# The last level of an eight-level tree taken as nodes times pair sums and nodes times t times pair differences, and a new order in the last group

## The chip, the cores and the metric

The kernel runs on one core of one Trainium2 chip. The metric is the device time of one execution in microseconds (us). The profile is of one execution of its own; its times count from the start of its span. Five engines run their own instruction streams and meet at semaphores: TensorE (PE, with its weight loads as PEld), VectorE (DVE), ScalarE (ACT), GpSimd (POOL) and SyncE (SP), which issues DMAs.

## The reference

Three layers follow one another: a state-space token layer that makes 16 x 256 rows of 256 channels, a linear-attention block with a 256-1024-256 MLP, and a soft decision tree with residual. The change lies in the tree. Cut to what matters, with x the normalised rows:

```python
q = x @ Wq.T
gate = sigmoid(q @ routers.T)                 # 255 nodes, breadth first
lp = ones(BT, 256)
for level in range(8):
    n = 2 ** level
    half = 256 // (2 * n)
    g = gate[:, n - 1:2 * n - 1]
    f = stack([1.0 - g, g], axis=-1)          # left, right
    lp = lp * broadcast(f[..., None], (BT, n, 2, half)).reshape(BT, 256)
ret = lp @ leaf_values
out = h + ret @ Wout_w.T + Wout_b
```

Each of the 128 nodes of the last level splits its probability p into p(1 - g) for an even leaf and pg for the odd leaf beside it. With g = (1 + t) / 2, where t is a tanh, the two leaves with rows E and O add p(E + O) / 2 + pt(O - E) / 2 to the result.

## The kernel before

The rows go in 8 groups of 512 (4 tiles of 128). All matrix products of the blocks run on PE in three passes of a split in two parts: an operand X is held as a high part Xh and a low part Xl (`three`, lines 333 to 338: h times h, l times h, h times l). So each product that depends on data needs a copy on ACT that makes the high part and a subtraction on DVE that makes the low part.

**Setup (0 to about 42 us).** Weights are loaded and combined on PE while DVE makes the tables of the token layer. `leafraw` (leaf values, channels in rows) is multiplied with `woutraw` into bank 5 (line 1721, fp32); ACT copies the result back to `leafraw` (line 690), so that from then on `leafraw[:, k, :]` holds the combined rows of leaves 128k to 128k + 127. The same bank arithmetic gives fc1's added bias (line 1727), which ACT copies at line 799 before PE starts on the tokens (line 1628). Later, in the token and attention stages, `leafraw` is split into `leafh` (ACT, line 853, with a factor 2^-8) and `leafl` (DVE, line 1316).

**Turns (about 190 to 443 us).** A turn of about 36.7 us runs the attention of one group, the MLP of the group before it and the tree of the group before that; there are seven. PE's order is written by hand (`turn` in the PE block). For the tree, `leaf_probabilities` on DVE builds the probabilities in two buffers in turn, `lpA` and `lpB`: level by level a right child (line 1400, th + 1 times the node) and a left child (line 1403, twice the node minus the right child). The eighth level writes 4 x 256 values to `lpB`. PE turns them (line 1655, eight transposes into banks 6 and 7), ACT makes `lTh` (line 862), DVE makes `lTl` (line 1351), and `rows_out` multiplies with `leafh`, `leafl`; DVE adds and stores (`finish`, line 1411).

**The last group (from about 443 us).** It is worked in two halves of 256 rows, half 0 and half 1, to shorten what nothing else can cover. The PE order at the end is: gate products of half 0, the leaf products of the group before, x4 transposes of half 1, gate products of half 1 (`last_gate(1)`), transposes of half 0's leaves (`last_lT(0)`, line 1939), leaf products of half 0 (`last_leaf(0)`, 12 matmuls), `last_lT(1)`, `last_leaf(1)` (12 matmuls). ACT takes two tanhs for each tile, one for each sign (`last_tanh`, line 995), then makes `lTh` of a half (`last_leaf_high`, lines 1002 and 1006). Half 0 uses `th` for these signs, half 1 uses a buffer of `r2`. DVE runs `last_tree` (lines 1554 and 1562, one instruction a level since both signs are there), `last_leaf_low` (lines 1569 and 1574) and `last_finish` (line 1581). `finish(LAST - 1)` (line 1411), which belongs to the group before, stands between them on DVE. Instructions of an engine run in the order in which they are written; waits on semaphores hold everything behind them on that engine.

Of the kernel before, what the change touches and what calls it, by code (L numbers as in the profile page):

```python
# [5 lines left out]
ALU = mybir.AluOpType  # L6
# [4 lines left out]
P = 128  # L11
B, H, N, L = 16, 256, 64, 256
D = L
# [22 lines left out]
TT = 4  # L36
# [8 lines left out]
STATS = {4: (7,), 5: (8,), 6: (9,), 7: (10, 11), 8: (12,), 9: (13,), 10: (14,), 11: (15,)}  # L45
LEVELS = 8
LEAVES = 256

# [3 lines left out]
DVE_U = DVE_POWERS + 4 + 4 + 4 + 5  # L52
DVE_W1 = DVE_U + 3
DVE_W2 = DVE_W1 + 2 + KD
# [7 lines left out]
def vit_tower(nc, logdt, inv_ar, a_im, b_ri, c_ri, n1g, n1b, qkvT, projT, proj_b, n2g, n2b, fc1T, fc1_b,  # L62
              fc2T, fc2_b, wq, routersT, leafT, woutT, wout_b, consts, out):
    with ExitStack() as ctx:
# [220 lines left out]
        def last_tiles(h):  # L285
            return slice(2 * h, 2 * h + 2)
# [181 lines left out]
        def _(pool):  # L468
# [151 lines left out]
            def last_out_bias(h):  # L620
                x = last_tiles(h)
                pool.wait_ge(zh1[h], CREDIT + 1)
                pool.wait_ge(x2T, CREDIT + GROUPS)
                pool.wait_ge(tree, CREDIT + 16 * LAST)
                if h == 1:
                    pool.wait_ge(ztr[0], CREDIT + LEVELS)
                pool.tensor_tensor(att[:, x, :], h1[:, x, :], woutbias[:, :].unsqueeze(1).to_broadcast([P, 2, D]),
                                   ALU.add).then_inc(zo1[h], 1)
# [8 lines left out]
        def _(act):  # L637
# [213 lines left out]
            act.activation(gateh[:, :, :], routraw[:, :, :], ACT.Copy).then_inc(act_set, 1)  # L851
            step(CHUNKS - FIRST + 1)
            act.activation(leafh[:, :, :], leafraw[:, :, :], ACT.Copy, scale=2.0 ** -LEVELS).then_inc(act_set, 1)
            for s in range(CHUNKS - FIRST + 2, SPREAD):
# [31 lines left out]
            def turn(it, a, m, f):  # L886
# [19 lines left out]
                if f:  # L906
                    act.wait_ge(gtmm, CREDIT + it - 1)
                    act.wait_ge(tree, CREDIT + 16 * (it - 2))
                    for b in range(2):
                        act.activation(th[:, 2 * b:2 * b + 2, :], bank(6 + b), ACT.Tanh, scale=0.5).then_inc(  # L910
                            thdone, 1)
# [53 lines left out]
            def tanh():  # L965
                act.wait_ge(gtmm, CREDIT + LAST)
                act.wait_ge(tree, CREDIT + 16 * (LAST - 1))
                for b in range(2):
                    act.activation(th[:, 2 * b:2 * b + 2, :], bank(6 + b), ACT.Tanh, scale=0.5).then_inc(thdone, 1)
# [17 lines left out]

            def last_tanh(h):
                act.wait_ge(zv4[h], CREDIT + 3)
                act.wait_ge(tree, CREDIT + 16 * LAST)  # L990
                act.wait_ge(h1done, CREDIT + 11 * LAST - 9)
                for t in range(2):
                    act.wait_ge(zgt[h], CREDIT + t + 1)
# [42 lines left out]
            last_x4_high(1)  # L1036
            last_tanh(1)
            last_leaf_high(0)
            last_leaf_high(1)
            last_store(0)  # L1040
# [4 lines left out]
        def _(dve):  # L1045
# [263 lines left out]

            step(CHUNKS - FIRST)  # L1310
            dve.wait_ge(act_set, 2)
            tt(projl[:, :, :], projraw[:, :, :], projh[:, :, :].bitcast(F32), ALU.subtract)
# [70 lines left out]
            def leaf_probabilities(g, first, last):  # L1383

                k = CREDIT + 16 * g
                if first == 0:
# [6 lines left out]
                for level in range(max(first, 1), last):  # L1394
                    n = 2 ** level
                    src, dst = ((lpA, lpB), (lpB, lpA))[level % 2 == 0]
                    pairs = dst[:, :, 0:2 * n].rearrange("p t (n s) -> p t n s", s=2)
# [148 lines left out]
            def last_tree(h, first, last):  # L1546
# [9 lines left out]
                for level in range(max(first, 1), last):  # L1556
# [3 lines left out]
                    nodes = src[:, 0:2 * n].unsqueeze(2).to_broadcast([P, 2 * n, 2])  # L1560
                    dve.wait_ge(done, CREDIT + level)
                    dve.scalar_tensor_tensor(pairs, signs[:, :, n - 1:2 * n - 1, :], 1.0, nodes,
                                             ALU.add, ALU.mult).then_inc(done, 1)
# [41 lines left out]
            last_tree(0, 4, LEVELS)  # L1605
            last_tree(1, 0, 5)
            last_leaf_low(0)
            last_tree(1, 5, LEVELS)
            finish(LAST - 1)
# [6 lines left out]
        def _(pe):  # L1616
# [34 lines left out]
            def transposes(src, b, done):  # L1651

                for k in range(KD):
                    for t in range(TT):
                        mm = pe.transpose(PS[:, b + k, t * P:(t + 1) * P], src[:, t, k * P:(k + 1) * P], ident)  # L1655
                mm.then_inc(done, 1)

            def y_transposes(s):
# [59 lines left out]
            pe.wait_ge(qkvld, 2)  # L1718
            for o in range(KD):
                for k in range(KD):  # L1720
                    mm = pe.matmul(PS[:, 5, o * D:(o + 1) * D], leafraw[:, k, o * P:(o + 1) * P], woutraw[:, k, :],
                                   start=k == 0, stop=k == KD - 1)
            mm.then_inc(pe_set, 1)
# [97 lines left out]
            def turn(it, a, m, f):  # L1821
# [43 lines left out]
                if f:  # L1865
                    pe.wait_ge(tree, CREDIT + 16 * (it - 1))
                    transposes(lpB, 6, lT)
                if m:
# [94 lines left out]
            def last_lT(h):  # L1963
                pe.wait_ge(ztr[h], CREDIT + LEVELS)
                last_transposes(lpB, h, zlT[h])

# [31 lines left out]
            last_fc2(12)  # L1998
            pe.wait_ge(tree, CREDIT + 16 * LAST)
            transposes(lpB, 6, lT)  # L2000
            last_fc2(13)
# [63 lines left out]
```

## Time and profile before

| | |
|---|---|
| median of 3 runs | 491.57 us (491.56 to 491.72) |
| the profiled execution's own time | 492.88 us |
| its span | 491.1 us |
| PE busy | 442.3 us (90%) |
| DVE busy | 346.6 us (71%) |
| ACT busy | 294.8 us (60%) |
| POOL busy | 191.5 us (39%) |

The span is what the profile covers; the profiled execution's own time holds 1.78 us around it. Busy shares are means over stages of different kinds: the setup, the tokens, the turns and the last group have different limits, and the stage that a change touches has to be read by itself.

### The profile page before, as it was taken

What the parts mean: (1) busy time and instruction counts of PE and PEld (TensorE: products, weight loads), DVE (VectorE), ACT (ScalarE), POOL (GpSimd) and SP (SyncE); (2) the same over time, 40 slices, a digit from 0 to 9 for tenths busy, and PEclk for the clock granted to TensorE, in tenths of its full rate; (3) what the DMA queues carried; (4) which work ended last, traced back from release to release, by engine and by line L of the source; (5) the groups of instructions that cost most, each with busy time, mean ns of one, the idle gap of its engine ahead of it and who ended that gap; (6) DMA issues with size and microseconds to landing.
All of it is one profiled execution on the core that took longest, in us unless ns stands there. A gap on an engine that the chain in (4) does not pass through costs nothing.

```text
span 491.1 us, 11436 instructions
## 1 busy us (share of the span) xinstructions
PE 442.3 (90%) x3881; PEld 404.0 (82%) x3881; DVE 346.6 (71%) x814; ACT 294.8 (60%) x617; POOL 191.5 (39%) x188
## 2 busy tenths in 40 slices
PE   0475778999999999999999999999999999998995
PEld 0165667887888898988998998998998998998994
DVE  4899996996877785546586486486486576574675
ACT  4734654889876776466366366366367367356551
POOL 0299997742432110515405405406406306306120
PEclk9965999999999999999999999999999999999995
DMA  4532668445352111001002002002002001001002
GB/s 129 185 137 71 177 175 223 109 111 157 101 119 89 63 44 35 31 1 44 1 2 85 0 0 85 0 0 85 0 0 85 0 0 43 0 0 45 1 1 85
DMA packets 39903, 30.95 MB, mean 63 GB/s; under 512 B 19520, under 2 KB 35264, under 8 KB 39872
## 3 DMA queue, kind: packets, MB, share of 16 engines
q1 hardware_dynamic: 28944, 27.48, 18.9%
q10 hardware_dynamic: 10928, 3.08, 2.7%
q8 instruction: 16, 0.26, 0.2%
q14 instruction: 15, 0.12, 0.1%
HBM read 17.97 MB, written 12.58 MB: 62 GB/s over the span
## 4 chain that ended last, share of the span: by engine, by line
PE 69%; DVE 12%; issue 6%; POOL 4%; ACT 4%; DMA 3%; SPq 1%; DVEq 0%; POOLq 0%; ACTq 0%
PE PS L336 19%; PE PS L338 18%; PE PS L337 18%; PE PS L1655 5%; PE PS L1697 3%; PE PS L1628 2%; POOL Wb L514 2%; DVE XY L1055 2%; DVE bst L1357 2%; DMA craw<-in_c_ri 1%; DMA aim<-in_a_im 1%; PE PS L1664 1%; PE PS L1780 1%; DVE gl L1380 1%; DVE PS L1055 1%
## 5 line engine op out<-in xcount | busy, mean ns | idle before, releaser
L867 ACT ACTIVATE PS<-PS,fc1bias 128x512 f32<-128x512 f32 x56 | 36.7, 655 | 76.3 <-PE PS L338 76.2
L336 PE MATMUL PS<-fc2h,gh 128*128 128x256 f32 x256 | 74.7, 292 | 3.7 <-DVE gl L1380 2.3
L567 POOL TENSOR_SCALAR pst<-mv 128x4 f32<-128x4 f32 x15 | 4.2, 282 | 179.4 <-DVE pst L1364 179.4
L338 PE MATMUL PS<-fc2l,gh 128*128 128x256 f32 x256 | 71.4, 279 | 0.0
L337 PE MATMUL PS<-fc2h,gl 128*128 128x256 f32 x256 | 71.3, 278 | 0.0
L1380 DVE TENSOR_TENSOR gl<-PS,gh 128x512 fp32r<-128x512 f32 x56 | 38.6, 690 | 37.8 <-ACT gh L870 35.1
L336 PEld LDWEIGHTS PS<-fc2h,gh 128*128 128x128 f32 x256 | 48.0, 188 | 9.0 <-DVE gl L1380 3.0
L336 PE MATMUL PS<-x2Th,fc1h 128*128 (+2 forms) x144 | 54.5, 378 | 0.0
L337 PE MATMUL PS<-x2Th,fc1l 128*128 (+2 forms) x144 | 53.0, 368 | 0.0
L338 PE MATMUL PS<-x2Tl,fc1h 128*128 (+2 forms) x144 | 52.9, 367 | 0.0
L337 PEld LDWEIGHTS PS<-fc2h,gl 128*128 128x128 f32 x256 | 48.2, 188 | 0.8
L338 PEld LDWEIGHTS PS<-fc2l,gh 128*128 128x128 f32 x256 | 48.1, 188 | 0.0
L1628 PE MATMUL PS<-M,Wa 128*64 128x64 f32 x480 | 32.0, 233 | 11.7 <-ACT Wa L717 4.3
L1628 PEld LDWEIGHTS PS<-M,Wa 128*64 128x64 f32 x480 | 29.8, 143 | 14.4 <-issue 9.6
L870 ACT ACTIVATE gh<-PS 128x512 fp32r<-128x512 f32 x56 | 33.5, 599 | 2.8
L1628 PE MATMUL PS<-M,Wb 128*64 128x64 f32 x480 | 31.5, 230 | 0.0
L338 PEld LDWEIGHTS PS<-x2Tl,fc1h 128*128 128x128 f32 x144 | 27.1, 189 | 4.7
L1628 PEld LDWEIGHTS PS<-M,Wb 128*64 128x64 f32 x480 | 29.8, 146 | 0.0
L336 PEld LDWEIGHTS PS<-x2Th,fc1h 128*128 128x128 f32 x144 | 27.2, 189 | 2.5
L337 PEld LDWEIGHTS PS<-x2Th,fc1l 128*128 128x128 f32 x144 | 27.2, 189 | 2.3
L514 POOL TENSOR_TENSOR Wa<-craw,U 128x768 f32<-128x768 f32 x16 | 26.0, 1623 | 3.4 <-DMA craw<-in_c_ri 1.5
L336 PE MATMUL PS<-qkvh,yh 128*128 128x512 f32 x64 | 26.4, 412 | 0.0
(256 smaller groups left out, 1412.9 us busy)
## 6 DMA issues: line engine op xcount, KB each, us to landing
h<-h_scratch SPq DMA_DIRECT2D x16, 256.0 KB, 3.4
q_scratch<-qe SPq DMA_DIRECT2D x16, 256.0 KB, 2.3
qf<-q_scratch SPq DMA_DIRECT2D x16, 256.0 KB, 3.0
out_tokens<-outb SPq DMA_DIRECT2D x14, 256.0 KB, 2.3
h_scratch<-tokev ACTq DMA_DIRECT2D x10, 256.0 KB, 3.1
craw<-in_c_ri SPq DMA_DIRECT2D x16, 128.0 KB, 2.5
craw<-in_c_ri SPq DMA_DIRECT2D x32, 64.0 KB, 2.4
h_scratch<-tokev SPq DMA_DIRECT2D x6, 256.0 KB, 2.8
```

The costliest lines, as they stand in the source:

```text
L336: pe.matmul(dst, ah, bh, start=start, stop=False, **kw)
L337: pe.matmul(dst, al, bh, start=False, stop=False, **kw)
L338: return pe.matmul(dst, ah, bl, start=False, stop=stop, **kw)
L514: pool.tensor_tensor(w[:, par, :, :, 1:ND].rearrange("p h c d -> p d h c"), c, u, ALU.mult).then_inc(wdone, 1)
L867: act.activation(bank(j % 2), bank(j % 2), ACT.Gelu, bias=fc1bias[:, j:j + 1]).then_inc(gact, 1)
L870: act.activation(gh[:, j % 2, :], bank(j % 2), ACT.Copy).then_inc(gact, 1)
L1055: link(dve.tensor_tensor(out_, a, b, op))
L1357: dve.bn_stats(bst[:, t, :], x[:, t, :]).then_inc(done, 1)
L1380: dve.tensor_tensor(gl[:, j % 2, :], bank(j % 2), gh[:, j % 2, :].bitcast(F32), ALU.subtract).then_inc(gldone, 1)
L1628: mm = pe.matmul(dst, w[:, par, i, :, :].rearrange("p c d -> p (c d)"), M[:, par, i, :, :].rearrange("p a e -> p (a e)"), start=x == 0, st ...
L1655: mm = pe.transpose(PS[:, b + k, t * P:(t + 1) * P], src[:, t, k * P:(k + 1) * P], ident)
L1697: mm = pe.matmul(PS[:, sums_bank(c), k * (P + 1):(k + 1) * (P + 1)], key, value, start=half == 0 and k == 0, stop=half == 1, skip_group_ch ...
```

## The change

The rows of the leaves are turned into pair sums and pair differences once, in the setup. PE's product at line 1721 is replaced by six: four that add the products of the even and of the odd leaves into the first half of bank 5 (the weights are every second column of `leafraw`), and two that give the odd leaves alone in its second half. DVE turns the odd rows into differences (2 x odd - sum) with one added instruction in the attention stage, and ACT's `leafh` waits for it.

The tree then stops at its 128 nodes (in `lpA`, after seven levels), and the last level is one product on DVE, t times the node, into the first 128 columns of `lpB`. The transposes take block k = 0 from `lpA` and block k = 1 from `lpB`. The number of transposes and of leaf products is as before. The semaphore `tree` counts 15 a group instead of 16. In the last group, ACT's tanhs of half 1 are cut in two, with `lTh` of half 0 between them, and DVE's tree of half 1 stands as a whole behind `lTl` of half 0; `last_lT` waits for level seven ahead of its first block and for level eight ahead of its second.

```diff
+TREE = 2 * LEVELS - 1
...
-DVE_W1 = DVE_U + 3
+DVE_W1 = DVE_U + 4
...
             step(CHUNKS - FIRST + 1)
+            act.wait_ge(dve_set, DVE_U + 1)
             act.activation(leafh[:, :, :], leafraw[:, :, :], ACT.Copy, scale=2.0 ** -LEVELS).then_inc(act_set, 1)
...
-            def last_tanh(h):
+            def last_tanh(h, tiles=range(2)):
                 act.wait_ge(zv4[h], CREDIT + 3)
-                act.wait_ge(tree, CREDIT + 16 * LAST)
+                act.wait_ge(tree, CREDIT + TREE * LAST)
                 act.wait_ge(h1done, CREDIT + 11 * LAST - 9)
-                for t in range(2):
+                for t in tiles:
...
             last_tanh(0)
             last_x4_high(1)
-            last_tanh(1)
+            last_tanh(1, (0,))
             last_leaf_high(0)
+            last_tanh(1, (1,))
             last_leaf_high(1)
...
             step(CHUNKS - FIRST)
+            link(dve.scalar_tensor_tensor(leafraw[:, 1, :], leafraw[:, 1, :], 2.0, leafraw[:, 0, :], ALU.mult,
+                                          ALU.subtract))
             dve.wait_ge(act_set, 2)
             tt(projl[:, :, :], projraw[:, :, :], projh[:, :, :].bitcast(F32), ALU.subtract)
...
                 for level in range(max(first, 1), last):
                     n = 2 ** level
+                    if level == LEVELS - 1:
+                        dve.wait_ge(tree, k + 2 * level)
+                        dve.tensor_tensor(lpB[:, :, 0:n], th[:, :, n - 1:2 * n - 1], lpA[:, :, 0:n],
+                                          ALU.mult).then_inc(tree, 1)
+                        continue
...
                     dve.wait_ge(done, CREDIT + level)
+                    if level == LEVELS - 1:
+                        dve.tensor_tensor(b[:, 0:2 * n].rearrange("p (t n) -> p t n", t=2),
+                                          signs[:, :, n - 1:2 * n - 1, 1],
+                                          a[:, 0:2 * n].rearrange("p (t n) -> p t n", t=2), ALU.mult).then_inc(done, 1)
+                        continue
...
             last_tree(0, 4, LEVELS)
-            last_tree(1, 0, 5)
             last_leaf_low(0)
-            last_tree(1, 5, LEVELS)
+            last_tree(1, 0, LEVELS)
             finish(LAST - 1)
...
+            def leaf_transposes():
+
+                for k, src in enumerate((lpA, lpB)):
+                    for t in range(TT):
+                        mm = pe.transpose(PS[:, 6 + k, t * P:(t + 1) * P], src[:, t, 0:P], ident)
+                mm.then_inc(lT, 1)
...
-            for o in range(KD):
+            for side in range(2):
                 for k in range(KD):
-                    mm = pe.matmul(PS[:, 5, o * D:(o + 1) * D], leafraw[:, k, o * P:(o + 1) * P], woutraw[:, k, :],
-                                   start=k == 0, stop=k == KD - 1)
+                    pe.matmul(PS[:, 5, 0:D], leafraw[:, k, side::2], woutraw[:, k, :],
+                              start=side == 0 and k == 0, stop=side == 1 and k == KD - 1)
+            for k in range(KD):
+                mm = pe.matmul(PS[:, 5, D:2 * D], leafraw[:, k, 1::2], woutraw[:, k, :], start=k == 0,
+                               stop=k == KD - 1)
             mm.then_inc(pe_set, 1)
...
                 if f:
-                    pe.wait_ge(tree, CREDIT + 16 * (it - 1))
-                    transposes(lpB, 6, lT)
+                    pe.wait_ge(tree, CREDIT + TREE * (it - 1))
+                    leaf_transposes()
...
             def last_lT(h):
-                pe.wait_ge(ztr[h], CREDIT + LEVELS)
-                last_transposes(lpB, h, zlT[h])
+                for k, leaves in enumerate((lpA, lpB)):
+                    pe.wait_ge(ztr[h], CREDIT + LEVELS - 1 + k)
+                    src = leaves[:, last_tiles(h), :].rearrange("p t x -> p (t x)")
+                    for t in range(2):
+                        mm = pe.transpose(last_turned(h, k)[:, t * P:(t + 1) * P], src[:, t * P:(t + 1) * P], ident)
+                    if h == 1 or k == KD - 1:
+                        mm.then_inc(zlT[h], 1)
```

Two places show the new order. On ACT, at the end of the program, before (`r_130` takes the tanhs of half 1, two for each tile; the first `lTh` row is half 0's, the second half 1's):

```order
L986 ACTIVATE x4Th<-PS 128x256 x2
L995 ACTIVATE r_130<-PS,pst_144 128x256 x4
L1002 ACTIVATE lTh<-PS 128x2x256
L1006 ACTIVATE lTh<-PS 128x256 x2
L1010 DMA out_tokens<-x_124 128x256 x2
```

and on ACT in the changed kernel:

```order
L988 ACTIVATE x4Th<-PS 128x256 x2
L997 ACTIVATE r_130<-PS,pst_144 128x256 x2
L1004 ACTIVATE lTh<-PS 128x2x256
L997 ACTIVATE r_130<-PS,pst_144 128x256 x2
L1008 ACTIVATE lTh<-PS 128x256 x2
L1012 DMA out_tokens<-x_124 128x256 x2
```

Half 0's `lTh` moved ahead of the two tanhs of half 1's second tile. On DVE, at the same place, before (`lpB<-th` is the last level of half 0's tree; the rows that read `r_130` are half 1's tree; the 128x2x256 row is half 0's `lTl`):

```order
L1562 SCALAR_TENSOR_TENSOR lpB<-th,lpA 128x512
L1554 TENSOR_SCALAR lpA<-r_130 128x4
L1562 SCALAR_TENSOR_TENSOR lpB<-r_130,lpA 128x8
L1562 SCALAR_TENSOR_TENSOR lpA<-r_130,lpB 128x16
L1562 SCALAR_TENSOR_TENSOR lpB<-r_130,lpA 128x32
L1562 SCALAR_TENSOR_TENSOR lpA<-r_130,lpB 128x64
L1569 TENSOR_TENSOR lTl<-PS,lTh 128x2x256
L1562 SCALAR_TENSOR_TENSOR lpB<-r_130,lpA 128x128
L1562 SCALAR_TENSOR_TENSOR lpA<-r_130,lpB 128x256
L1562 SCALAR_TENSOR_TENSOR lpB<-r_130,lpA 128x512
L1411 TENSOR_TENSOR outb<-PS,o_133 128x512 x2
L1574 TENSOR_TENSOR lTl<-PS,lTh 128x256 x2
```

and on DVE in the changed kernel:

```order
L1573 TENSOR_TENSOR lpB<-th,lpA 128x256
L1584 TENSOR_TENSOR lTl<-PS,lTh 128x2x256
L1564 TENSOR_SCALAR lpA<-r_130 128x4
L1577 SCALAR_TENSOR_TENSOR lpB<-r_130,lpA 128x8
L1577 SCALAR_TENSOR_TENSOR lpA<-r_130,lpB 128x16
L1577 SCALAR_TENSOR_TENSOR lpB<-r_130,lpA 128x32
L1577 SCALAR_TENSOR_TENSOR lpA<-r_130,lpB 128x64
L1577 SCALAR_TENSOR_TENSOR lpB<-r_130,lpA 128x128
L1577 SCALAR_TENSOR_TENSOR lpA<-r_130,lpB 128x256
L1573 TENSOR_TENSOR lpB<-r_130,lpA 128x256
L1421 TENSOR_TENSOR outb<-PS,o_133 128x512 x2
L1589 TENSOR_TENSOR lTl<-PS,lTh 128x256 x2
```

Half 0's `lTl` moved ahead of all of half 1's tree, and each tree's last level has half the elements.

## Rows read from the trace of the kernel before

**Rows 1.** Page, part 4: shares of the chain that ended last, by engine.

```profile
PE 69%; DVE 12%; issue 6%; POOL 4%; ACT 4%; DMA 3%; SPq 1%; DVEq 0%; POOLq 0%; ACTq 0%
```

**Rows 2.** Waits of PE, 150 to 470 us: total us, times, longest.

```profile
PE PS L336 <- DVE gl L1380: 2.3, 7, 0.8
```

**Rows 3.** Timeline of PE in a turn: start, us, instruction, [idle before <-releaser].

```profile
288.82 1.04 PE L1655 MATMUL PS<-const,lpB 128*128 128x128 f32 x8
```

**Rows 4.** Lines of DVE by shape: busy us, mean ns, idle before.

```profile
L1403 DVE SCALAR_TENSOR_TENSOR lpB<-lpA,lpB 128x512 f32<-128x512 f32 x7 | 4.9, 693 | 0.2
L1341 DVE TENSOR_TENSOR att<-PS,zrec 128x256 f32<-128x256 f32 x8 | 3.3, 416 | 0.0
```

**Rows 5.** Timelines of PE, DVE and ACT, last group, up to half 0's lTh.

```profile
476.27 0.28 PE L336 MATMUL PS<-gateh,x4Th 128*128 128x256 f32 x1
...
477.08 0.69 DVE L1562 SCALAR_TENSOR_TENSOR lpB<-th,lpA 128x512 f32<-128x512 f32 x1
477.56 0.28 PE L338 MATMUL PS<-gatel,x4Th 128*128 128x256 f32 x1
477.61 1.59 ACT L995 ACTIVATE r<-PS,pst 128x256 f32<-128x256 f32 x4 [2.06 <-PE PS L338]
477.83 0.66 PE L1939 MATMUL PS<-const,lpB 128*128 128x128 f32 x4
479.06 0.62 ACT L1002 ACTIVATE lTh<-PS 128x512 fp32r<-128x512 f32 x1
```

**Rows 6.** The same timelines, half 1's tree and half 0's leaf products.

```profile
479.23 0.17 DVE L1554 TENSOR_SCALAR lpA<-r 128x4 f32<-128x4 f32 x1 [1.46 <-ACT r L995]
...
480.22 0.69 DVE L1569 TENSOR_TENSOR lTl<-PS,lTh 128x512 fp32r<-128x512 f32 x1
481.05 0.55 PE L336 MATMUL PS<-leafh,lTh 128*128 128x256 f32 x1 [2.56 <-DVE lTl L1569]
481.59 0.69 DVE L1562 SCALAR_TENSOR_TENSOR lpB<-r,lpA 128x512 f32<-128x512 f32 x1
482.20 1.28 DVE L1411 TENSOR_TENSOR outb<-PS,o 128x512 f32<-128x512 f32 x2
```

**Rows 7.** The same timelines, from half 1's transposes to its leaf products.

```profile
483.75 1.05 PE L1939 MATMUL PS<-const,lpB 128*128 128x128 f32 x4
484.47 0.75 ACT L1006 ACTIVATE lTh<-PS 128x256 fp32r<-128x256 f32 x2 [4.80 <-PE PS L1939]
484.96 0.76 DVE L1574 TENSOR_TENSOR lTl<-PS,lTh 128x256 fp32r<-128x256 f32 x2 [1.47 <-ACT lTh L1006]
485.53 0.55 PE L336 MATMUL PS<-leafh,lTh 128*128 128x256 f32 x1 [0.73 <-DVE lTl L1574]
```

**Rows 8.** Timelines of ACT and DVE, a 128x512 high part and its low part.

```profile
467.45 0.60 ACT L982 ACTIVATE x4Th<-PS 128x512 fp32r<-128x512 f32 x1 [0.94 <-PE PS L1939]
...
468.14 0.69 DVE L1538 TENSOR_TENSOR x4Tl<-PS,x4Th 128x512 fp32r<-128x512 f32 x1 [0.51 <-ACT x4Th L982]
```

**Rows 9.** Windows: busy us of PE, PEld, DVE, ACT, POOL; clock; DMA; GB/s.

```profile
70.00:80.00 10.00, 7.80 (x207) 7.39 (x208) 7.01 (x16) 3.88 (x10) 7.40 (x8) 1.00 0.82 218
...
480.00:481.00 1.00, 0.00 (x0) 0.00 (x0) 0.96 (x4) 0.00 (x0) 0.00 (x0) 0.69 0.00 0
...
486.00:488.00 2.00, 2.00 (x11) 2.00 (x11) 0.48 (x3) 0.00 (x0) 0.00 (x0) 0.50 0.40 132
```

**Rows 10.** Timeline of PE, the longest idle stretch between 47 and 470 us.

```profile
79.05 0.66 PE L1664 MATMUL PS<-const,xh 128*128 128x128 f32 x4 [1.49 <-DVE xh L1213]
```

**Rows 11.** Timelines of PE and ACT in the setup.

```profile
30.60 3.19 PE L1721 MATMUL PS<-woutraw,leafraw 128*128 128x256 f32 x8
...
37.59 0.39 ACT L722 ACTIVATE PS<-XY 128x256 f32<-128x256 f32 x1 [3.15 <-DVE XY L1055]
...
41.63 0.49 PE L1628 MATMUL PS<-M,Wa 128*64 128x64 f32 x4 [3.93 <-DVE M L1148]
```

**Rows 12.** Timeline of DVE behind the place of the added instruction.

```profile
119.15 0.69 DVE L1230 TENSOR_TENSOR yl<-PS,yh 128x512 fp32r<-128x512 f32 x1 [1.44 <-ACT yh L754]
```

More of the change, by code:

```diff
@@ L623, in last_out_bias @@
                 pool.wait_ge(x2T, CREDIT + GROUPS)
-                pool.wait_ge(tree, CREDIT + 16 * LAST)
+                pool.wait_ge(tree, CREDIT + TREE * LAST)
                 if h == 1:
@@ L907, in turn @@
                     act.wait_ge(gtmm, CREDIT + it - 1)
-                    act.wait_ge(tree, CREDIT + 16 * (it - 2))
+                    act.wait_ge(tree, CREDIT + TREE * (it - 2))
                     for b in range(2):
@@ L966, in tanh @@
                 act.wait_ge(gtmm, CREDIT + LAST)
-                act.wait_ge(tree, CREDIT + 16 * (LAST - 1))
+                act.wait_ge(tree, CREDIT + TREE * (LAST - 1))
                 for b in range(2):
@@ L1383, in leaf_probabilities @@
             def leaf_probabilities(g, first, last):
-                k = CREDIT + 16 * g
+                k = CREDIT + TREE * g
                 if first == 0:
@@ L1998, in _ @@
             last_fc2(12)
-            pe.wait_ge(tree, CREDIT + 16 * LAST)
-            transposes(lpB, 6, lT)
+            pe.wait_ge(tree, CREDIT + TREE * LAST)
+            leaf_transposes()
             last_fc2(13)
```

## The prediction

> **What bounds the kernel now.** I read the page first. The chain that ended last runs over PE for 69% of the span and over DVE for 12% [rows 1], so in most stages only less work on PE, or less waiting of PE, moves the end. The change takes work from DVE and leaves PE's matmuls in the turns as they are, so the question is where PE waits for the tree. The waits of PE over the turns answer it: PE waits 2.3 us in seven turns, always for `gl` at a turn's start [rows 2], none of it for the tree. The transposes that read the tree's output start in a turn without any idle time before them [rows 3]. So the tree is hidden there, and the last group is left, which I read in order of time.
>
> There PE has nothing to cover the tree with. Its last gate product of half 1 starts at 477.56, the transposes of half 0's leaves at 477.83; then it stands for 2.56 us until half 0's leaf products can start at 481.05 [rows 5, 6]. The reader is to see who is late in this stretch. The transposes have ended at 478.49, but ACT runs all four tanhs of half 1 from 477.61 and takes `lTh` only at 479.06; then DVE runs five levels of half 1's tree from 479.23 and takes `lTl` only at 480.22, though `lTh` has ended at 479.68 [rows 5, 6]. Twice an in-order engine does half 1's work first while PE waits for half 0's. After that all is one chain: 12 leaf products, transposes, ACT, DVE, 12 leaf products, end [rows 7].
>
> In the same stretch the clock falls. The mean granted clock is 0.69 between 480 and 481 and 0.50 at 486 to 488 [rows 9]: it went from 2.4 to 1.2 GHz at about 480 + (0.69 - 0.50) / 0.50 = 480.38, 1.9 us into PE's idle time. The 12 leaf products of half 0 take 483.75 - 481.05 = 2.70 us, 0.225 each; the gate products before them ran at (477.56 - 476.27) / 11 = 0.117 each [rows 5 to 7].
>
> **The change, part by part.**
>
> Turns. The last level falls from two instructions of 128x512 to one, so DVE loses about 0.69 us in each of six turns with a tree, and once more in the last group [rows 4]. PE does not wait for it there [rows 2, 3]: worth 0. If the new product cost as much as both old ones it would still be covered as now.
>
> Setup. PE's fp32 products at line 1721 go from 8 instructions to 12 (each written product is two). Eight took 3.19 us [rows 11], so four more cost about 1.6 us. PE then stands idle for 3.93 us until the tokens' tables are ready [rows 11]: hidden, 0. What is queued behind on ACT is the copy of `leafraw`, then the table copy at 37.59, which waits for DVE now; the products end near 33.8 today, so 35.4 plus 0.6 for the copy is 36.0, in time [rows 11]. The weights are now every second column, and no row shows such a load. From below it costs nothing beyond the plain form, 0.40 us an instruction; from above twice that, as if each column cost a second read. I take the plain form, the nearest row; the upper end is a rival below. 
>
> Attention stage. DVE gets one instruction of 128x256, about 0.42 [rows 4], just ahead of a stretch in which it idles 1.44 us for ACT [rows 12]: hidden. `leafh` waits for it with microseconds to spare.
>
> Last group, half 0. Its last level shrinks from 0.69 to one product of 128x256 with one operand at step two, between 0.42 (the nearest form) and 0.69 [rows 4, 5]. It ends at about 477.5 instead of 477.77, so PE starts the transposes behind its last gate product, at 477.56 + 0.12 = 477.68, and ends them at 478.34. ACT now has two tanhs ahead of `lTh`, not four: four held it from 477.61 to 479.06, 0.36 each, so it is free at 478.34. I take `lTh` at 478.40 (0.1 later if the transposes hand over slowly). From a high part's start to its low part's start DVE took 468.14 - 467.45 = 0.69 where nothing stood in front [rows 8], and nothing does now: `lTl` at 479.09. From `lTl` to PE was 481.05 - 480.22 = 0.83. So half 0's leaf products start at 479.92, 1.13 earlier, and PE's idle time falls from 2.56 to about 1.6.
>
> The clock. Idle for 1.9 us ended in the fall; idle for 1.49 at 79.05 did not, with a mean of 1.00 over 70 to 80 [rows 9, 10]. 1.6 lies between. Either it falls at the same time, 480.38: then about four of the 12 products run at 0.117, eight at 0.225, and PE is done at 482.18. Or it holds through these products: PE is done at 479.92 + 1.5 = 481.4.
>
> Half 1's tree. Its second tile's tanhs now come behind `lTh`, whose 0.62 holds ACT about 0.5: they start at 478.9 and 479.26. The tree started 0.53 after the last tanh's start (477.61 + 3 x 0.36 = 478.70, tree at 479.23), so now at 479.79. Levels one to seven took 481.59 - 479.23 = 2.36 with `lTl` in the middle, which held DVE 0.6; without it 1.76, so they end at 481.55. The last level ends at 482.0 (482.3 at the upper end), and `outb`, 1.28, at 483.3.
>
> Half 1's transposes and the end. In the first case PE is free at 482.18, after the tree: the transposes start 483.75 - 482.18 = 1.57 earlier. `lTl` follows them by 484.96 - 483.75 = 1.21, at 483.39, just after `outb`, so all of it stays 1.57 earlier [rows 7]. In the second case the transposes start with the tree at 481.6, but DVE is in `outb` until 483.28; the leaf products follow `lTl` by 0.57, at 483.85, 1.68 before today's 485.53. Both land together, since `outb` bars the second. With half 1's products at 0.225 as now, the rest is unchanged.
>
> Sum: 0 (turns) + 0 (setup) + 0 (attention stage) - 1.65 (between 1.57 and 1.68). The profiled execution, 492.88, becomes 491.2. It was 1.31 above the median of the runs; I take the gain over as it is: 491.57 - 1.65 = 489.9.
>
> **Rivals.**
>
> 1. The clock holds to the end. Then half 1's 12 products also run at 0.117: a further 12 x 0.108 = 1.3. For it: the second idle time, from about 482.4 to 483.85, is 1.45, no longer than the stretch that kept its clock [rows 10]. Against it: two such stretches lie close together, with few products between. Total gain 3.0: 488.6.
>
> 2. The clock is low before half 0's products start, at 479.92 instead of 480.38. Then all 12 run at 0.225 as today, and only the 1.13 of the earlier start is left: 490.4. For it: the fall would only have to come half a microsecond earlier. Against it: the idle time starts only 0.15 earlier.
>
> 3. The change shortens a wait that runs without a profile do not have. These are 1.31 us shorter than the profiled one, and that is what half 0's products at full clock would save. If their clock holds, half 0's products end at 482.55 before the change, half 1's `lTl` is soon barred by `outb` until 483.48, and its leaf products start at 484.1; after the change at 483.85. Gain 0.25: 491.3, no change that can be told. Against it: profiling has a cost of its own.
>
> 4. Slower: the loads of every second column. At twice the plain 0.40 the 12 instructions take 9.6 us from 30.60 on and end at 40.2, were none of them hidden; ACT's copy of `leafraw` then ends at 40.8, and the table copy that DVE's product chain waits for slips from 37.59 by 3.2 us. Less 1.65, that is 493.1. It decides from 0.53 us an instruction on, where the products end at 37.0; below that it costs nothing, and slower than before needs more than 0.67. For it: no row shows the form. Against it: weight loads run beside the products before them, so a slow load shows only in part.
>
> **How the numbers follow.** The forecast has 0.42, the clock to the end 0.22, the low clock 0.13, the wait that is not there 0.15, the slow loads 0.08. Its own range is 489.7 to 490.2. The range for all has to reach the clock that holds (488.6) and, to leave out no more than 2 in 10, the wait that is not there (491.3): 488.5 to 491.3. 0.2%, about 1.0 us, is what a measurement can tell from no change. Faster by more: 0.42 + 0.22 + 0.10 of the low clock's 0.13 (its 1.13 lies near the bound) = 0.74. Within: 0.15 + 0.03 = 0.18. Slower: 0.08.
>
> **What would show it right or wrong.** In the changed kernel's timeline: half 0's `lTh` behind two tanhs near 478.4 and its `lTl` near 479.1 with no tree level of half 1 in front; PE's idle time before half 0's leaf products about 1.6 instead of 2.56; the granted clock between 479.9 and 482 tells which case holds; half 1's transposes near 482.2, or 481.6 with `outb` ending just before `lTl`. The turns should keep their 36.7 us and the tokens should start at 41.6; a later start is rival 4. It is wrong if PE's wait for half 0 stays above 2 us, if half 1's transposes wait for its tree past 482.2, or if the end moves by less than 1 us though both products start early.

## The result, and the profile after

The changed kernel took 490.59 us (median of 12 runs, 489.95 to 491.10), the kernel before 491.78 in the same rounds (12 runs, 490.31 to 492.61): ratio 0.9978, 95% interval 0.9967 to 0.9988. Run again in later rounds it took 490.78, ratio 0.9982 (0.9971 to 0.9993). So it is faster by 1.0 to 1.2 us. The profiled execution took 490.52 with a span of 488.7; before it was 492.88 with 491.1, a difference of 2.36, twice that of the medians.

The chain that ended last is made up nearly as before [rows 1], and PE's waits in the turns are the same seven, 2.3 us in all [rows 2]. The first fence is part 4 of the page, the second the waits of PE from 150 to 470 us (total, times, longest).

```profile
PE 69%; DVE 13%; issue 6%; POOL 5%; ACT 3%; DMA 3%; SPq 1%; DVEq 0%; POOLq 0%; ACTq 0%
```

```profile
PE PS L337 <- DVE gl L1385: 2.3, 7, 0.8
```

The last group, from the timelines of PE, ACT and DVE (start, us, instruction, idle before and what ended it); these lines answer to [rows 5 to 7]:

```profile
478.10 0.28 PE L339 MATMUL PS<-gatel,x4Th 128*128 128x256 f32 x1
478.14 0.86 ACT L997 ACTIVATE r<-PS,pst 128x256 f32<-128x256 f32 x2 [2.06 <-PE PS L339]
478.22 0.38 PE L1992 MATMUL PS<-const,lpA 128*128 128x128 f32 x2
478.91 0.60 ACT L1004 ACTIVATE lTh<-PS 128x512 fp32r<-128x512 f32 x1
479.61 0.69 DVE L1584 TENSOR_TENSOR lTl<-PS,lTh 128x512 fp32r<-128x512 f32 x1 [1.57 <-ACT lTh L1004]
480.29 0.17 DVE L1564 TENSOR_SCALAR lpA<-r 128x4 f32<-128x4 f32 x1
480.45 0.35 PE L337 MATMUL PS<-leafh,lTh 128*128 128x256 f32 x1 [1.63 <-DVE lTl L1584]
...
482.20 0.44 PE L1992 MATMUL PS<-const,lpA 128*128 128x128 f32 x2
482.52 1.28 DVE L1421 TENSOR_TENSOR outb<-PS,o 128x512 f32<-128x512 f32 x2
482.73 0.79 ACT L1008 ACTIVATE lTh<-PS 128x256 fp32r<-128x256 f32 x2 [2.48 <-PE PS L1992]
483.72 0.74 DVE L1589 TENSOR_TENSOR lTl<-PS,lTh 128x256 fp32r<-128x256 f32 x2
484.28 0.35 PE L337 MATMUL PS<-leafh,lTh 128*128 128x256 f32 x1 [1.18 <-DVE lTl L1589]
485.68 0.76 DVE L1596 TENSOR_TENSOR x<-PS,att 128x256 f32<-128x256 f32 x2 [0.56 <-PE PS L339]
```

Read from the last gate product, so that what lies ahead drops out: half 0's leaf products start 480.45 - 478.10 = 2.35 behind it, before 3.49; PE's idle time is 1.63 instead of 2.56. Half 1's `lTh` starts at 482.73, but its `lTl` only when `outb` is done, at 483.72.

The clock is the second difference. Windows of the changed kernel (busy us of PE, PEld, DVE, ACT, POOL; granted clock; DMA; GB/s):

```profile
480.00:482.00 2.00, 1.55 (x12) 1.47 (x12) 1.79 (x8) 0.26 (x1) 0.00 (x0) 1.00 0.00 0
...
484.00:486.00 2.00, 1.65 (x12) 1.47 (x12) 1.44 (x5) 0.00 (x0) 0.00 (x0) 1.00 0.63 216
```

It stays at 2.4 GHz to the end, where the profiled execution of before fell to 1.2 GHz [rows 9]. Both halves' leaf products run at 0.117 each.

A third difference is new, and it costs. Behind the last turn DVE stands 0.53 us between two steps of a normalisation, at 445.86. Before, the same place showed 0.15. Timelines of DVE, first the changed kernel, then the kernel before:

```profile
445.86 0.38 DVE L1366 BATCH_NORM_AGGREGATE mv<-bst 128x2 f32<-128x6 f32 x4 [0.53 <-DVE bst L1362]
```

```profile
445.33 0.38 DVE L1361 BATCH_NORM_AGGREGATE mv<-bst 128x2 f32<-128x6 f32 x4 [0.15 <-DVE bst L1357]
```

The 0.38 is handed on: half 1's first gate product starts at 476.80, 34.82 us behind the last turn's `outb` (441.98), instead of at 476.27, 34.45 behind it (441.82) [rows 5].

### The profile page after: what moved, and what is told of

Its sections match the earlier page's. It is cut to its first block, busy times and chain, and to the rows that moved or that the text cites. A ratio compares the mean times of both kernels' runs of the same rounds, so it can differ in the third digit from the quotient of the medians.

```text
span 488.7 us, 11436 instructions
## 1 busy us (share of the span) xinstructions
PE 438.4 (90%) x3885; PEld 400.6 (82%) x3885; DVE 341.8 (70%) x808; ACT 294.6 (60%) x617; POOL 191.6 (39%) x188
## 4 chain that ended last, share of the span: by engine, by line
PE 69%; DVE 13%; issue 6%; POOL 5%; ACT 3%; DMA 3%; SPq 1%; DVEq 0%; POOLq 0%; ACTq 0%
PE PS L337 19%; PE PS L339 18%; PE PS L338 18%; PE PS L1669 4%; PE PS L1718 3%; PE PS L1642 2%; POOL Wb L515 2%; DVE XY L1058 2%; DVE bst L1362 2%; DMA aim<-in_a_im 1%; DMA craw<-in_c_ri 1%; PE PS L1676 1%; PE PS L1685 1%; POOL Wa L515 1%; PE PS L1804 1%
## 5 line engine op out<-in xcount | busy, mean ns | idle before, releaser
L515 POOL TENSOR_TENSOR Wb<-craw,U 128x768 f32<-128x768 f32 x16 | 26.5, 1658 | 0.0
```

The source lines that it names most:

```text
L515: pool.tensor_tensor(w[:, par, :, :, 1:ND].rearrange("p h c d -> p d h c"), c, u, ALU.mult).then_inc(wdone, 1)
```

## The experiments

Theory A is the forecast's: the order lets half 0's products start earlier, and that is the gain. Theory B: as long as the clock holds, DVE sets the end in either order and the change is worth nothing; what it ends is the fall of the clock, which comes in a part of the executions of the kernel before. The median alone can't tell them apart, so two readings stand beside it. One is the mean granted clock of each run: where the profile shows 1.00 from 48 us to the end, the mean is 0.979 to 0.983. Only a long fall shows in it: 0.983 less half a clock over 4 us of 491 is 0.979 too. The other is the length of the last stretch in the profiled execution, from the start of the last turn's `outb` to that of half 1's last addition `x`; it leaves out what came earlier, which differs by up to 1.0 us (`outb` starts at 441.74 to 442.74). In the kernel before it is 487.90 - 441.82 = 46.08 (timeline of DVE), in the changed kernel 485.68 - 441.98 = 43.70:

```profile
441.82 1.29 DVE L1411 TENSOR_TENSOR outb<-PS,o 128x512 f32<-128x512 f32 x2 [1.43 <-PE PS L338]
...
487.90 0.99 DVE L1581 TENSOR_TENSOR x<-PS,att 128x256 f32<-128x256 f32 x2 [1.52 <-PE PS L338]
```

| kernel | median us (lowest to highest) | ratio to before (95%) | last stretch, us | PE idle ahead of half 0's products |
|---|---|---|---|---|
| before | 491.55 to 492.05 in five sets of rounds | | 46.08 (clock fell) | 2.56 |
| changed | 490.59 (489.95 to 491.10) | 0.9978 (0.9967 to 0.9988) | 43.70 | 1.63 |
| order_alone | 491.49 (490.89 to 492.43) | 0.9995 (0.9983 to 1.0008) | 43.80 | 1.63 |
| arith_alone | 492.45 (490.86 to 492.92) | 1.0013 (1.0001 to 1.0025) | 44.04 | 2.77 |
| before_fill | 490.94 (490.48 to 492.24) | 0.9984 (0.9973 to 0.9995) | 43.68 | 0.19 |
| order_fill | 491.22 (490.33 to 491.58) | 0.9995 (0.9984 to 1.0006) | 43.74 | 0.20 |
| after_fill | 491.54 (490.50 to 493.83) | 1.0009 (0.9995 to 1.0024) | 43.68 | 0.21 |
| after_fill_first | 490.81 (489.95 to 490.97) | 0.9976 (0.9966 to 0.9987) | 43.70 | 0.20 |
| after_pad | 490.29 (489.73 to 491.17) | 0.9977 (0.9966 to 0.9988) | 43.20 | 1.63 |
| outb_early | 490.45 (489.89 to 491.21) | 0.9972 (0.9960 to 0.9984) | 43.23 | 1.64 |
| outb_early_pad | 489.65 (489.21 to 490.60) | 0.9957 (0.9941 to 0.9972) | 42.73 | 1.64 |
| old_order_outb_fill | 489.92 (489.06 to 490.46) | 0.9967 (0.9952 to 0.9981) | 43.24 | none shown |
| old_order_outb | 491.28 (489.31 to 492.39) | 0.9986 (0.9970 to 1.0002) | 43.19 | 2.33 |

**The two halves of the change.** order_alone is the kernel before with the ACT and DVE lines of the new order (`last_tanh(1, (0,))`, `last_leaf_high(0)`, `last_tanh(1, (1,))`; `last_leaf_low(0)` ahead of `last_tree(1, 0, LEVELS)`) and nothing else. arith_alone is the changed kernel with those lines put back.

> The kernel before with the new order of the last group alone (ACT: two tanhs of half 1 behind lTh of half 0; DVE: lTl of half 0 ahead of half 1's tree); the tree's arithmetic as before. Theory A (the order removes PE's stall, the arithmetic is covered): half 0's leaf products start about 2.6 us behind the last gate product instead of 3.5, and the median lies within 0.4 us of the changed kernel's 490.6; half 1's tree is one 0.27 longer, so perhaps 490.8, less up to 0.4 if the 0.38 us that DVE lost behind the loop does not return here. Rival (the shorter last level does it): the median stays at the kernel before, 491.6 to 491.8.

> The changed kernel with the old order of the last group (all four tanhs of half 1 ahead of half 0's lTh, five levels of half 1's tree ahead of half 0's lTl). Theory A: the shorter last level takes 0.27 us off in each half where DVE is waited for, PE's idle time ahead of half 0's leaf products stays at 2.3 to 2.6 us, and the median lies at 491.3 to 491.8; if the 0.38 us of DVE behind the loop belongs to the new code, it is seen here and eats the rest. Rival (the arithmetic does it, in the turns or at the end): 490.6, as the changed kernel.

Neither alone gives the gain. order_alone has PE's short idle time, 1.63, and still lies 0.9 above the changed kernel (0.8 by the ratios), outside theory A's 0.4; in 5 of its 12 runs the mean clock is 0.969 to 0.976, lower than any profile with a held clock, so it fell. In its profiled run PE waits a second time, 0.82 us, at half 1's transposes for the whole last level, and a third time for `lTl`:

```profile
478.00 0.28 PE L338 MATMUL PS<-gatel,x4Th 128*128 128x256 f32 x1
...
480.56 0.36 PE L336 MATMUL PS<-leafh,lTh 128*128 128x256 f32 x1 [1.63 <-DVE lTl L1570]
483.03 0.66 PE L1939 MATMUL PS<-const,lpB 128*128 128x128 f32 x4 [0.82 <-DVE lpB L1563]
484.65 0.36 PE L336 MATMUL PS<-leafh,lTh 128*128 128x256 f32 x1 [0.97 <-DVE lTl L1575]
```

arith_alone is slower than before by 0.13%, just clear of its interval, where theory A had 491.3 to 491.8: it has the 0.38 on DVE and keeps the long idle time. Its profiled run was its fastest, and there the clock held although PE stood 2.77 us; in that execution the last stretch is 44.04, or 43.66 without the 0.38. What made its other runs slow is not shown: three have a mean clock of 0.974 or 0.975, but eight took 491.81 to 492.86 with 0.979, which leaves room for a short fall only. One idle time of 2.56 ended in a fall and one of 2.77 did not: such a wait costs 0 or over 2 us, by the execution (46.08 us of last stretch against 43.68 in the table). Timeline of PE in arith_alone:

```profile
478.15 0.28 PE L339 MATMUL PS<-gatel,x4Th 128*128 128x256 f32 x1
...
481.63 0.35 PE L337 MATMUL PS<-leafh,lTh 128*128 128x256 f32 x1 [2.77 <-DVE lTl L1583]
484.66 0.36 PE L337 MATMUL PS<-leafh,lTh 128*128 128x256 f32 x1 [0.94 <-DVE lTl L1588]
```

**The clock held by idle matmuls.** PE is kept busy where it stood, with products that nobody reads; all else is left:

```
+            def fill(n, bank):
+                for i in range(n):
+                    pe.matmul(PS[:, bank + i % 2, HT:2 * HT], gateh[:, 0, 0:P], leafh[:, 0, :], ...)
             last_lT(0)
+            fill(20, 0)        # order_fill, after_fill: 12
             last_leaf(0)
             last_lT(1)
+            fill(6, 4)         # order_fill, after_fill: 8
             last_leaf(1)
```

> The kernel before with 20 more matmuls of 128x256 on PE (2.3 us at 0.117) between half 0's transposes and its leaf products, and 6 (0.7 us) between half 1's, into columns of PSUM that nothing reads: PE is busy where it stood idle, nothing else changes. Theory B (most of what the medians differ by is the clock, which the 2.56 us idle time lets fall in a part of the executions): the granted clock holds to the end, the 24 leaf products run at 0.117, the times of the runs come together within 0.8 us, and the median is 490.2 to 490.6, no slower than the changed kernel. Rival (the start of the products is what counts, as the forecast had it): the median stays above 491.2, at most 0.6 below the kernel before.

> The kernel with the new order alone (old arithmetic), with the same idle matmuls as after_fill, to be set against the kernel before with idle matmuls (490.94): both hold the clock, and differ in the order alone. Theory B (with the clock held, DVE's chain of tree, outb and lTl ends last in either order, and the order is worth nothing): 490.7 to 491.3, within 0.3 of the kernel before with idle matmuls. Rival (the earlier start of half 0's products is worth what the forecast gave it, 1.1 to 1.6): 489.3 to 489.9.

> The changed kernel with 12 idle matmuls on PE (1.4 us at 0.117) between half 0's transposes and its leaf products and 8 (0.9 us) between half 1's. Theory B (the change has ended the fall of the clock already, PE's waits are too short for it now): nothing is left to hold, the median stays at 490.4 to 490.8, as the changed kernel. Rival (the clock still falls in a part of the executions of the changed kernel): the slower runs vanish, and the median falls to 490.1 to 490.3.

> The changed kernel with the 12 idle matmuls ahead of half 0's leaf products and none ahead of half 1's. after_fill had the span of the changed kernel (median 488.8) but 1.8 to 2.8 us of time outside it, where the changed kernel has 1.8, so its median of 491.54 did not answer its question. Theory B (the changed kernel holds its clock without help, and the time outside the span came with the idle matmuls close to the end): time outside the span 1.8 to 1.9, median 490.4 to 490.8. Rival (any idle matmuls bring it): time outside the span 1.8 to 2.8 again, median 491 to 491.6.

before_fill comes down by 0.16% though nothing up to half 0's products starts earlier, to 0.16 and 0.35 above the changed kernel's two medians; its lowest mean clock is 0.976, once. The rival's 491.2 is out, but theory B's 490.2 to 490.6 and its spread of 0.8 were missed too: the median is 490.94 and the spread 1.8, in part by time outside the span (1.8 to 3.0 us, where the kernel before has 1.7 to 1.8). The median spans leave that out: 489.8 to 490.3 for the kernel before, 489.1 for before_fill, 488.8 and 489.0 for the changed kernel, 489.7 for order_alone, 488.9 for order_fill. Its windows show PE at work and the clock at 1.00 where the kernel before had 0.69 and 0.50 [rows 9]:

```profile
480.00:482.00 2.00, 1.81 (x15) 1.64 (x14) 1.92 (x5) 0.00 (x0) 0.00 (x0) 1.00 0.00 0
...
484.00:486.00 2.00, 1.65 (x12) 1.46 (x12) 1.44 (x5) 0.00 (x0) 0.00 (x0) 1.00 0.81 280
```

The last stretch decides between the theories: with the clock held it is 43.68 in the old order and 43.74 in the new. The order by itself is worth nothing: PE is free earlier, but then waits 0.82 us for half 1's tree, which the order starts later, and in either order half 1's `lTl` starts just when `outb` is done. It is not DVE alone that sets the end, though: `lTh`, which comes from PE's chain, allows `lTl` at nearly the same moment (0.49 behind its start: 483.44 and 484.05). Timelines of PE, ACT and DVE, first before_fill, then order_alone:

```profile
477.49 0.28 PE L338 MATMUL PS<-gatel,x4Th 128*128 128x256 f32 x1
...
482.14 1.28 DVE L1411 TENSOR_TENSOR outb<-PS,o 128x512 f32<-128x512 f32 x2
...
482.95 0.66 ACT L1006 ACTIVATE lTh<-PS 128x256 fp32r<-128x256 f32 x2 [3.34 <-PE PS L1939]
483.44 0.76 DVE L1574 TENSOR_TENSOR lTl<-PS,lTh 128x256 fp32r<-128x256 f32 x2
484.01 0.36 PE L336 MATMUL PS<-leafh,lTh 128*128 128x256 f32 x1 [0.23 <-DVE lTl L1574]
```

```profile
482.89 1.28 DVE L1412 TENSOR_TENSOR outb<-PS,o 128x512 f32<-128x512 f32 x2
...
483.56 0.66 ACT L1006 ACTIVATE lTh<-PS 128x256 fp32r<-128x256 f32 x2 [3.20 <-PE PS L1939]
484.09 0.75 DVE L1575 TENSOR_TENSOR lTl<-PS,lTh 128x256 fp32r<-128x256 f32 x2
```

Behind the last gate product, half 1's leaf products start 484.01 - 477.49 = 6.52 in before_fill, 484.65 - 478.00 = 6.65 with the new order alone, 484.66 - 478.15 = 6.51 with the new arithmetic alone, and 484.28 - 478.10 = 6.18 in the changed kernel. So with the clock held only the two together bring anything, 0.34, and the 0.38 on DVE takes it back.

order_fill's 491.22 lies where theory B put it. after_fill missed both expectations: 491.54. Its profiled execution runs as the changed kernel's (43.68) and its median span is the same, 488.8, but its runs have 1.8 to 2.8 us of time outside the span, and four spans of 490.1 to 491.5 that no low clock explains. With idle matmuls ahead of half 0 alone (after_fill_first) the time outside is 1.8 in every run and the median 490.81, just at the upper end of what theory B expected: the changed kernel holds its clock without help. Of the changed kernel's 24 runs none has a mean clock under 0.979; of 107 runs of the kernel before 56 have, with a median of 492.16. The ten at 0.983 have one of 490.80, close to the changed kernel; the 41 at 0.979 spread from 490.17 to 492.98, and whether the slow ones among them had a short fall is not shown.

**Where the 0.38 comes from.** Two empty semaphore instructions in DVE's setup move what lies behind the turns two places on:

```
+            for _pad in range(2):
+                apart(dve)
             link(dve.memset(ones[:, :], 1.0))
```

> The changed kernel with two empty semaphore instructions on DVE in the setup, so that the instructions behind the turns lie two places further on in DVE's program, about where they lay before the change. Theory (the 0.53 us between bn_stats and bn_aggr behind the last turn, 0.15 in the three kernels with the old arithmetic, comes from where the instructions lie and not from what they do): the idle time goes back to 0.15, half 1's gate products start 0.38 earlier against the last turn's outb, and the median is 490.1 to 490.3. Rival (it belongs to the new arithmetic, a wait that the changed tree brings): 0.53 stays, and the median stays at 490.5 to 490.7.

The median, 490.29, is within the theory's range, and the idle time is back to 0.14, as these lines of DVE's timeline show (444.69 + 1.40 = 446.09, 0.14 ahead of the second):

```profile
444.69 1.40 DVE L1364 BATCH_NORM_STATS2 bst<-h 128x6 f32<-128x256 f32 x4
446.23 0.38 DVE L1368 BATCH_NORM_AGGREGATE mv<-bst 128x2 f32<-128x6 f32 x4
```

The six profiled executions with the new arithmetic and no padding show 0.53, the four with the old 0.15. So the place of the instructions decides, not their work. That DVE waits there for instructions to be loaded fits, but no run shows it. The last stretch shortens by 0.50, 0.12 more than the place accounts for.

**A version that beats both.** `outb` belongs to the group before, so it can be done earlier, and DVE waits 1.57 us ahead of half 0's `lTl`:

```
             last_tree(0, 4, LEVELS)
+            finish(LAST - 1)
             last_leaf_low(0)
             last_tree(1, 0, LEVELS)
-            finish(LAST - 1)
```

> The changed kernel with outb (1.28 us on DVE) moved ahead of half 0's lTl, into the 1.57 us in which DVE waits for lTh. Theory A (outb bars half 1's lTl by 0.55 us): lTl of half 1 follows its lTh by 0.45 to 0.7, half 1's leaf products start 0.5 us earlier, and the median is 490.0 to 490.2. Rival (what is moved up only delays half 0's lTl, and PE's idle time moves from half 1 to half 0): 490.5 to 490.9.

> The changed kernel with outb ahead of half 0's lTl and with the two empty instructions of after_pad. From the last turn's outb to the last addition of half 1 the changed kernel took 43.70 us, outb early alone 43.23, the empty instructions alone 43.20. Theory (two separate causes, so they add up): 42.8, and a median 0.7 to 0.9 below the changed kernel in the same rounds. Rival (one hides the other, the end is bound by something else by then): 43.1 to 43.2, and a median within 0.5 of the changed kernel.

> The changed kernel once more, in the same rounds as the other two, to set them against it. Both theories: 490.4 to 490.8.

outb_early moves half 1's products as expected: PE's wait ahead of them falls from 1.18 to 0.69. The last stretch shortens by 0.47. Its median, 490.45, is above the 490.0 to 490.2 expected; by the ratios it lies 0.3 and 0.5 us below the changed kernel's two medians, which is within the intervals. With the padding the two gains add up: the last stretch is 42.73, shorter by 0.97, and the median of six runs 489.65 against the changed kernel's 490.78 in the same rounds, 1.1 us where 0.7 to 0.9 was expected. Timeline of PE in outb_early_pad:

```profile
480.10 0.36 PE L337 MATMUL PS<-leafh,lTh 128*128 128x256 f32 x1 [1.64 <-DVE lTl L1586]
483.44 0.36 PE L337 MATMUL PS<-leafh,lTh 128*128 128x256 f32 x1 [0.69 <-DVE lTl L1591]
```

The last pair tests theory B from the other side. old_order_outb has the new arithmetic, the padding and the old order on ACT; on DVE `outb` comes first, then `last_tree(1, 0, 3)`, `last_leaf_low(0)`, `last_tree(1, 3, LEVELS)`. old_order_outb_fill adds 20 and 4 idle matmuls.

> The new arithmetic with the old order on ACT, and on DVE outb first (behind half 0's tree), then three levels of half 1's tree, lTl of half 0, the other five levels; 20 and 4 idle matmuls on PE, and the two empty instructions of after_pad. Theory B (the clock held, the end follows from DVE alone, and outb fits into DVE's wait): half 1's tree ends 0.4 us earlier than with outb early in the new order, and with the 0.38 behind the turns the median is 489.6 to 490.0, faster than the changed kernel. Rival (half 0's products, which start only 3.8 us behind the last gate product, end last): 490.3 to 490.8.

> The kernel old_order_outb_fill without its idle matmuls: PE stands idle about 2.5 us ahead of half 0's leaf products again, nothing else differs. Theory B (the idle time lets the clock fall in a part of the executions): most runs 1 to 2 us slower than with the idle matmuls, median 490.7 to 491.7, and a spread of over 1.5 us. Rival (the idle time costs nothing as long as DVE sets the end): the median stays at 489.7 to 490.1.

The median with the idle matmuls, 489.92, is where theory B put it, but its reason that the end follows from DVE alone missed: half 1's `lTl` waits 1.00 us for `lTh`, so PE's chain ends later. Timeline of DVE in old_order_outb_fill:

```profile
483.44 0.76 DVE L1590 TENSOR_TENSOR lTl<-PS,lTh 128x256 fp32r<-128x256 f32 x2 [1.00 <-ACT lTh L1008]
```

Without the idle matmuls the same kernel is 1.4 us slower in the median (0.9 by the ratios, as the two ran in different rounds) and its runs spread over 3.1 us instead of 1.4. Half of them have a mean clock of 0.974 to 0.976 and a median of 491.87; the other half, with 0.979 to 0.983, has one of 490.37. Its profiled execution held the clock, and there the last stretch is as long as with them (43.19 and 43.24). So the idle time costs nothing in some executions, and in the others the medians of the halves put it at 1.5 us.

## Why the prediction was right or wrong, step by step

- **Turns, 0.** Right: the same waits, and DVE's last level there is now one instruction of 692 ns a turn where there were two.
- **Setup, 0.** Right, but the 1.6 us for four more products did not come. The products of every second column are done by 33.53 + 1.03 = 34.56, ahead of the 35.4 forecast, in 3.27 us where the eight before took 3.19, since most of them ran at 2.4 GHz (medians of 380 and 379 ns) and most of the eight at 1.2 (634 ns). The idle time ahead of the tokens is 3.82 instead of 3.93 [rows 11]. They start at 41.85 instead of 41.63, but not for rival 4's reason: ACT's table copy waits for DVE 2.60 us, until 37.80. Even in outb_early_pad, where the products end at 35.88, it waits for DVE 1.14 us. Rival 4 is out. The first line is the timeline of PE with the last four of the twelve, the others are the loads and the products of these four (least, median and most ns, first and last start):

```profile
33.53 1.03 PE L1745 MATMUL PS<-woutraw,leafraw 128*128 128x256 f32 x4
```

```profile
L1745 PEld LDWEIGHTS PS<-woutraw,leafraw x4: 195/196/197, 33.3 to 34.0; 128*128 128x128 f32 x4
L1745 PE MATMUL PS<-woutraw,leafraw x4: 379/379/379, 33.5 to 34.2; 128*128 128x256 f32 x4
```

  The products take 379 ns, the least that the plain form showed before. That agrees with the line rule that the prediction named from the Trainium skill (Advanced Engine Details and Errata, Memory Cachelines).
- **Attention stage, 0.** Right: the added instruction takes 0.41, and DVE's idle time behind it falls from 1.44 to 1.03 [rows 12].
- **Half 0's early start.** Right to 0.01: 2.35 behind the last gate product where 479.92 - 477.56 = 2.36 was forecast. `lTh` and `lTl` stand where it put them.
- **The bar by `outb`.** Right as a wait: `lTl` would have followed `lTh` by 0.49, at 483.22, and starts at 483.72. But the forecast used it only to say that both cases of the clock land together. It did not ask what the same bar does to the kernel before once its clock holds: in before_fill half 1's leaf products start only 0.34 later behind the last gate product than in the changed kernel. Rival 3 did that sum and got a gain of 0.25; the last stretch says 0.0 (43.68 and 43.70), and 0.48 with the padding, without the 0.38 on DVE (43.20).
- **The clock.** This step failed. It took the fall at 480.38 as a date, and the low clock in half 1 as given. In the changed kernel's profile the clock held to the end (rival 1's condition, which had 0.22), and in its other runs the mean clock shows no fall either; in the kernel before it fell in some executions and not in others. Rival 1's 488.6 did not come, since it too took its gain off the one execution that fell.
- **The offset.** "I take the gain over as it is" was the other half of the same fault. The profiled execution was 1.31 above the median because it had the low clock in both halves; its last stretch is 46.08 against 43.68, that is 2.4 us. The median stands for a mixture of both kinds. Against that one execution the 1.65 was nearly right: half 1's leaf products start 7.97 - 6.18 = 1.79 earlier behind the last gate product [rows 5, 7]. From there to the last addition takes 1.40 instead of 2.37, which is the clock, and the 0.38 on DVE is lost: 1.79 + 0.97 - 0.38 = 2.38 = 46.08 - 43.70. Rival 3 saw what the 1.31 was, but laid it to whether a run has a profile, and let the clock hold through half 0's products in all runs without one. Nor was it a cost of profiling, which rival 3 set against itself: the changed kernel's profiled execution took 490.52, beside its median of 490.59.
- **What the sum lacked.** The 0.38 on DVE behind the turns stands in no term. It took back what the shorter last levels gave in the new order: with the clock held, new order and old arithmetic take 43.74, with the new arithmetic 43.70, with the padding 43.20.

So the time came out at 490.59, inside the range and with the right sign, but 0.4 above the forecast's own 489.7 to 490.2, and by another sum. Not -1.65 from an earlier start in every run, but: beside executions of the kernel before whose clock held the changed kernel gains next to nothing (the ten at a mean of 0.983 have a median of 490.80, and the lowest of each set, 490.17 to 490.37, stands beside 489.95 and 490.25), beside one whose clock fell it gained 2.4, and the medians lie 1.0 to 1.2 apart, close to the 1 us under which the prediction counted itself wrong. That the time came into the range was luck in part: how often the clock of the kernel before falls sets how far the medians lie apart, and no term stands for it. Low mean clocks went away with both halves of the change in place, 0 of 24 runs, and not with one alone (5 and 3 of 12); why it takes both stays open.

## What to carry to other kernels

Before a gain is read off one profiled execution, see whether its clock is that of the other runs: a stretch at 1.2 GHz in a serial tail can belong to that execution alone, and what the profile calls late may not be late without it. Work the tail out at both clocks, for the kernel before and the one after; a wait of PE that another engine hides at full clock may still be worth removing, since it is the idle time that puts the clock at risk. Where an engine waits in the tail, look for work of its own whose inputs are there already, as `outb` here, and put it in that place.

## What the runs showed of the hardware

- An idle time of PE of the same order costs nothing or over 2 us, by the execution: 2.77 us with the clock at 1.00 throughout (arith_alone), 2.56 us with a fall to 1.2 GHz (the kernel before). With idle matmuls in that place the profile of the kernel before shows 1.00 as well, and 1 of 12 runs has a mean under 0.979 (before_fill).
- Where DVE's instructions lie can cost 0.38 us at a place whose work has not changed (idle 0.53 instead of 0.15), and two empty instructions far ahead take it away (0.14, after_pad).
- Idle matmuls close to the end come with time outside the span: 1.8 to 3.0 us in before_fill, order_fill and after_fill, 1.7 to 1.9 in the runs without idle matmuls. With four there (old_order_outb_fill) it is up to 2.1, with twelve ahead of half 0's products alone (after_fill_first) 1.8. What this time is was not found.
